# A message-passing layer on one core: the last product in column tiles, with the residual added in transposed form

## Chip, cores and metric

One Trainium2 chip, one of its cores. The metric is the device time of one execution in microseconds; lower is better. Times quoted from views are from one profiled execution.

## The reference

`x` is 100000 x 64, there are 50000 edges (sorted by `dst`) with 64 attributes each. Cut to what matters:

```python
edge_in = concat([edges, x[dst], x[src]])            # 50000 x 192
new_edges = relu(edge_in @ We1 + be1) @ We2 + be2    # 50000 x 64
agg = segment_sum(new_edges, dst, 100000)
h2 = relu(concat([agg, x]) @ Wn1 + bn1)              # 100000 x 128
new_nodes = h2 @ Wn2 + bn2
out = layernorm(x + new_nodes)                       # each row of 64, eps 1e-5
```

## The kernel before

Edges are worked in 98 groups of 512 (U = 4 tiles of 128), nodes in 98 halves of 1024 (two groups of 512, w = 0 and 1). A pipeline interleaves both: a loop iteration `i` is a pair of steps, s = 0 (even) and s = 1 (odd); step g = 2i + s works edge group g and node half h = g - 5 (LAG = 5). The first and last iterations are unrolled. There are 98 steps with edges (0 to 97), of which the last 93 have nodes too, and five steps (98 to 102) with nodes only. A plan, counted at the start from `dst`, says which rows of the stored messages each half needs; `plan_ready` lets every engine enter the path described here. All five engines run their own instruction streams and wait for one another by semaphores, in an order written out by hand:

- **TensorE**: turns the edge rows (`turn_edges` L714 and L716 in even steps; `pick_receivers` L727 with `turn_senders` L736 in odd ones), then for the former half the second part of the last layer (`new_nodes(h - 1, 1)`, L803), turns x (`turn_x` L785), the hidden layer of the edges (L758 and L764, or L744 to L746 in `hide_picked`), adds x's part to the hidden layer of the nodes (`hide_x` L795, row tiles of 64), the messages of w = 0 (`add_messages` L825), the edges' messages (`message_edges` L776), the messages of w = 1, and the first part of the last layer (`new_nodes(h, 0)`). A float32 product is two records of load and matmul, a transpose one.
- **ScalarE**: copies transposed tiles from PSUM (L955, L956, L962, L963, `copy_nodes` L1002), applies the relus (L971, L974; `relu_nodes` L1008 for w = 0 and at once w = 1), takes the root of the variance (`root_nodes`), stages the ids of gathers (`stage_ids` L929), copies the rows of receivers in the odd step (`halve_receivers` L1071), and issues the stores and the loads of edge rows.
- **VectorE**: `add_nodes` adds x to `ps_new` (L1287) and the bias to the sum (L1291), then statistics (L1295, L1302); `norm_nodes` centers and scales (L1311, L1322); `make_onehots` L1338, `make_picks` L1348, `make_receivers_low` L1354, `make_rec` L1213.
- **GpSimd** gathers rows of x for each group (8 indirect DMAs for an even group, L605 and L609; 4 for an odd one, L614), each group after the former use of its buffer was turned.
- **SyncE** issues 8 loads of message windows (L491), two of x (L380) and the loads of picks and receivers (L460, L453) a step ahead.

In the last layer before, the relu's output is the stationary operand, 128 columns, and the weight of 64 columns moves:

```python
for u in range(U):
    mm = pe.matmul(ps_new[:, (w * U + u) * D:(w * U + u + 1) * D],
                   nhid[:, w, u * P:(u + 1) * P], wn2_sb[:, :], start=True, stop=True)
```

## Time and profile before

| | us |
|---|---|
| median of 3 runs | 923.45 (918.51 to 923.74) |
| the profiled execution | 924.15 |
| its span on the core | 922.4 |
| mean granted TensorE clock | 0.988 of full speed |
| TensorE matmuls busy | 882.3 |
| VectorE busy | 775.4 |
| GpSimd busy | 615.4 |
| ScalarE busy | 448.4 |

The span is what the engines' records cover, the profiled time has 1.7 us more around it. Busy times overlap between engines. PEld is TensorE's weight load, which overlaps the matmuls; its start times follow one another in a steady rhythm and are used here as TensorE's clockwork.

### The profile page before, as it was taken

To read this page: it belongs to the slowest core of one execution; us is meant where nothing else is said; L and a number is where in the kernel's file an instruction comes from. 1 tells how busy PE (TensorE), PEld (TensorE's weight loads), DVE (VectorE), ACT (ScalarE), POOL (GpSimd) and SP (SyncE) were. 2 spreads that over 40 slices of the span, in tenths; PEclk is the share of its full clock that TensorE was granted. 3 is DMA by queue.
4 is the path that set the end of the run, shared out by engine and by line. 5 is a ranking of instruction groups with operands and counts; after the bars stand their busy time and mean duration, and the time that the engine had idled before them with its cause. 6 is when DMAs were issued, how large, how long until landed. Compare 5 with 4: busy or idle time off the path is not lost.

```text
span 922.4 us, 30212 instructions
## 1 busy us (share of the span) xinstructions
PE 882.3 (96%) x7789; PEld 794.3 (86%) x7789; DVE 775.4 (84%) x2818; ACT 448.4 (49%) x888; POOL 615.4 (67%) x604
## 2 busy tenths in 40 slices
PE   2779999999999999999999999999999999999985
PEld 2568998998998998999999899899899899899885
DVE  7326988888988988888888888898898898888887
ACT  1224545545554555555555554554555455555432
POOL 6676777777677677677767767767767767777300
PEclk9969999999999999999999999999999999999998
DMA  4477899899989989889989889988989989989763
GB/s 107 103 179 171 221 219 233 225 218 242 222 222 236 222 219 235 224 218 233 225 220 235 226 223 229 228 221 224 230 223 224 235 221 221 235 224 227 194 157 96
DMA packets 384826, 195.25 MB, mean 212 GB/s; under 512 B 186377, under 2 KB 362561, under 8 KB 384801
## 3 DMA queue, kind: packets, MB, share of 16 engines
q1 hardware_dynamic: 253447, 110.84, 51.0%
q10 hardware_dynamic: 112538, 64.83, 23.4%
q0 software_dynamic: 18816, 19.31, 10.4%
q8 instruction: 9, 0.15, 0.1%
q14 instruction: 16, 0.13, 0.0%
HBM read 143.04 MB, written 51.80 MB: 211 GB/s over the span
## 4 chain that ended last, share of the span: by engine, by line
PE 92%; DVE 5%; issue 2%; ACT 0%; DMA 0%; ACTq 0%; DVEq 0%; SPq 0%
PE ps_nh L825 20%; PE ps_new L803 17%; PE ps_nh L795 10%; PE ps_msg L776 9%; PE ps_s L727 7%; PE ps_eh L744 5%; PE ps_node L785 5%; PE ps_eh L764 3%; PE ps_eh L758 3%; PE ps_er L736 3%; PE ps_er L714 2%; PE ps_s L758 2%; PE ps_eh L745 1%; PE ps_eh L746 1%; PE ps_s L716 1%
## 5 line engine op out<-in xcount | busy, mean ns | idle before, releaser
L605 POOL DMA_INDIRECT edge_recv<-in_x,gather_ids x196 | 198.1, 1011 | 125.7 <-PE ps_s L716 74.2
L609 POOL DMA_INDIRECT sender<-in_x,gather_ids x196 | 214.1, 1092 | 59.7 <-issue 47.2
L614 POOL DMA_INDIRECT edge_recv<-in_x,gather_ids x196 | 201.3, 1027 | 62.1 <-issue 61.5
L825 PE MATMUL ps_nh<-onehot,windows 128*128 128x128 f32 x1568 | 216.3, 281 | 0.0
L825 PEld LDWEIGHTS ps_nh<-onehot,windows 128*128 128x128 f32 x1568 | 189.9, 191 | 11.9
L803 PE MATMUL ps_new<-wn_sb,nhid 128*128 128x64 f32 x1568 | 196.7, 269 | 0.9 <-ACT nhid L1008 0.3
L1008 ACT ACTIVATE nhid<-ps_nh,bn_c 128x512 f32<-128x512 f32 x196 | 134.4, 687 | 129.6 <-PE ps_nh L825 124.5
L803 PEld LDWEIGHTS ps_new<-wn_sb,nhid 128*128 128x128 f32 x1568 | 190.2, 192 | 1.9 <-ACT nhid L1008 1.8
L1287 DVE TENSOR_TENSOR y<-ps_new,xt 128x512 f32<-128x512 f32 x98 | 67.3, 687 | 63.2 <-PE ps_new L803 63.1
L1338 DVE TENSOR_TENSOR onehot<-place,in_block 128x1024 f32<-128x1024 f32 x98 | 119.9, 1223 | 0.0
L795 PEld LDWEIGHTS ps_nh<-node_t,wn_xx 64*128 64x128 f32 x1568 | 95.4, 188 | 21.6 <-issue 17.0
L795 PE MATMUL ps_nh<-node_t,wn_xx 64*128 64x128 f32 x1568 | 109.2, 279 | 3.4 <-ACT node_t L1002 3.4
L1295 DVE BATCH_NORM_STATS2 stats<-y 128x6 f32<-128x64 f32 x784 | 108.9, 212 | 3.3
L776 PE MATMUL ps_msg<-we2n,ehid 128*128 128x128 f32 x784 | 107.2, 281 | 0.7 <-ACT ehid L974 0.7
L776 PEld LDWEIGHTS ps_msg<-we2n,ehid 128*128 128x128 f32 x784 | 98.8, 198 | 0.8 <-ACT ehid L974 0.8
L1213 DVE TENSOR_TENSOR rec<-ps_msg,be2n_b 128x512 f32<-128x512 f32 x98 | 67.0, 683 | 27.0 <-PE ps_msg L776 20.7
L727 PE MATMUL ps_s<-pick,xparts 128*128 128x128 f32 x588 | 77.8, 283 | 3.8 <-issue 2.8
L1302 DVE BATCH_NORM_AGGREGATE meanvar<-stats 128x2 f32<-128x6 f32 x784 | 63.1, 153 | 18.4 <-DVE stats L1295 15.5
L1002 ACT ACTIVATE node_t<-ps_node 128x512 f32<-128x512 f32 x98 | 58.5, 597 | 40.0 <-PE ps_node L785 26.5
L1322 DVE TENSOR_TENSOR res<-res,rstd 128x512 f32<-128x512 f32 (+1 forms) x99 | 67.9, 686 | 10.2
L727 PEld LDWEIGHTS ps_s<-pick,xparts 128*128 128x128 f32 x588 | 72.0, 198 | 4.5 <-issue 4.5
L962 ACT ACTIVATE recv_t<-ps_s 128x512 fp32r<-128x512 f32 x49 | 29.3, 597 | 87.5 <-PE ps_er L736 87.5
(127 smaller groups left out, 1226.6 us busy)
## 6 DMA issues: line engine op xcount, KB each, us to landing
windows<-messages SPq DMA_DIRECT2D x784, 65.0 KB
messages<-rec ACTq DMA_DIRECT2D x97, 260.0 KB
xt<-in_x SPq DMA_DIRECT2D x195, 128.0 KB
out<-res ACTq DMA_DIRECT2D x97, 256.0 KB
xwin<-in_x SPq DMA_DIRECT2D x196, 96.0 KB
rel_b<-rels SPq DMA_DIRECT2D x49, 256.0 KB
edge_recv<-in_edge_attr ACTq DMA_DIRECT2D x97, 128.0 KB
edge_recv<-in_x,gather_ids POOLq DMA_INDIRECT x392
```

The source lines that it names most:

```text
L605: pool.indirect_dma_start(out=edge_recv[:, s, u, D:2 * D], out_offset=None, in_=x, in_offset=bass.IndirectOffsetOnAxis(ap=gather_ids[:, s, ...
L609: pool.indirect_dma_start(out=sender[:, s, u * D:(u + 1) * D], out_offset=None, in_=x, in_offset=bass.IndirectOffsetOnAxis(ap=gather_ids[: ...
L614: pool.indirect_dma_start(out=edge_recv[:, s, u, D:2 * D], out_offset=None, in_=x, in_offset=bass.IndirectOffsetOnAxis(ap=gather_ids[:, s, ...
L727: pe.matmul(ps_s[:, u * P:(u + 1) * P], xparts[:, u, k, :], pick[:, k, u * P:(u + 1) * P], start=(k == 0), stop=(k == SPAN - 1))
L776: mm = pe.matmul(ps_msg[0:n, u * H:(u + 1) * H], ehid[:, s, u * P:u * P + n], we2n[:, :], start=True, stop=True)
L795: pe.matmul(ps_nh2[w][:, u * P:(u + 1) * P], wn1_xx[w * D:(w + 1) * D, :], node_t[w * D:(w + 1) * D, u * P:(u + 1) * P], start=(u == 0), s ...
L803: mm = pe.matmul(ps_new[:, (w * U + u) * D:(w * U + u + 1) * D], nhid[:, w, u * P:(u + 1) * P], wn2_sb[:, :], start=True, stop=True)
L825: mm = pe.matmul(ps_nh2[w][:, :].rearrange("p (u b r) -> p b u r", u=U, b=U)[:, b, :, :], windows[:, 1 - s, U * w + b, 0:H], onehot[:, 1 - ...
L1008: act.activation(nhid[:, w, :], ps_nh2[w][:, :], ACT.Relu, bias=bn1_c[:, 0:1]).then_inc(n_relu, 1)
L1295: st = dve.bn_stats(stats[:, u, :], by_row[:, u, :])
L1322: dve.tensor_tensor(result[:, r, :], result[:, r, :], rstd[:, r].unsqueeze(2).to_broadcast([P, n, D]), ALU.mult)\
L1338: dve.tensor_tensor(onehot[:, slot, :, :], place[:, :].unsqueeze(1).to_broadcast([P, BLOCKS, P]), in_block[:, slot, :].unsqueeze(2).to_bro ...
```

## The change

- `new_nodes` uses the weight (64 columns) as the stationary operand and moves the relu's output, 128 columns; w = 0 goes to partitions 0 to 63 and w = 1 to 64 to 127 of `ps_msg`. Both parts are done at once, one step later, behind the turning of the edges. The edges' messages use the same bank before and after.
- VectorE adds bias and x in one instruction to this transposed result, from a second buffer of `node_t`, into `sum_t` (`sum_nodes`); TensorE transposes it back into `ps_new` (`turn_back`, 4 transposes per half); the statistics and the centering read `ps_new`, one step later than before (`node_stats(h - 2)`, `norm_nodes(h - 2)`).
- ScalarE does `relu_nodes(h, 1)` last in its step, behind the store, the ids and `halve_receivers`; `root_nodes` comes earlier in the step and for half h - 2.
- VectorE makes `make_rec` ahead of `make_onehots`. The first picks and the first receivers' parts are made ahead of `plan_ready`.
- TensorE does 36 products of the identity ahead of the plan (`stay_warm`) and 20 in step 3 ahead of turning group 4; nothing reads them.
- SyncE loads x first in its step and waits for the transpose of x instead of the addition. The bias is loaded as two columns instead of one broadcast (17 weight loads instead of 16). One more pair of steps is unrolled at the end.

The core of the diff (the general path, the declarations, and functions moved unchanged are left out):

```diff
-        LAST = (NPAIRS - 1 + LAG) // 2
+        LAST = (NPAIRS + 1 + LAG) // 2
...
-                        sp.wait_ge(n_added, h - 1)
+                        sp.wait_ge(n_turned, h - 1)
...
+                        if load_next:
+                            load_x(h + 1, s, not (half_is(i, s, -1) or half_is(i, s, 0)))
...
-                        if load_next:
-                            load_x(h + 1, s, not (half_is(i, s, -1) or half_is(i, s, 0)))
...
+            def stay_warm(bank, n):
+                for k in range(n):
+                    pe.matmul(bank[:, (k % U) * P:(k % U + 1) * P], ident[:, :], ident[:, :], start=True, stop=True)
             pe.wait_ge(s_const2, 3)
+            stay_warm(ps_er, 36)
             plan_count()
...
-            def new_nodes(h, w, first):
-                pe.wait_ge(n_relu, 2 * h + w + 1)
-                if w == 0 and not first:
-                    pe.wait_ge(n_added, h)
+                                  node_t[w * D:(w + 1) * D, slot, u * P:(u + 1) * P], start=(u == 0), stop=False)
+            def new_nodes(h):
+                pe.wait_ge(n_relu, 2 * h + 2)
                 for u in range(U):
-                    mm = pe.matmul(ps_new[:, (w * U + u) * D:(w * U + u + 1) * D],
-                                   nhid[:, w, u * P:(u + 1) * P], wn2_sb[:, :], start=True, stop=True)
+                    for w in range(2):
+                        mm = pe.matmul(ps_msg[w * D:(w + 1) * D, u * P:(u + 1) * P], wn2_sb[:, :],
+                                       nhid[:, w, u * P:(u + 1) * P], start=True, stop=True)
                 mm.then_inc(n_new, 1)
+            def turn_back(h, first):
+                pe.wait_ge(n_summed, h + 1)
+                if not first:
+                    pe.wait_ge(n_centered, h)
+                for u in range(U):
+                    t = pe.transpose(ps_new[:, u * P:(u + 1) * P], sum_t[:, u * P:(u + 1) * P], ident[:, :])
+                t.then_inc(n_back, 1)
...
                         if has_half(i, s, -1):
-                            new_nodes(h - 1, 1, False)
+                            pe.wait_ge(rec_made, 2 * i + s if edges_too else EG)
+                            new_nodes(h - 1)
...
                         if turned_ahead(i + s, 1 - s):
+                            if 2 * i + s == 3:
+                                stay_warm(ps_new, 20)
                             turn_group(i + s, 1 - s)
                         if edges_too:
+                            if has_half(i, s, -1):
+                                pe.wait_ge(n_summed, h)
                             message_edges(i, s)
+                        if has_half(i, s, -1):
+                            turn_back(h - 1, half_is(i, s, 1))
                         if nodes_too:
                             add_messages(i, s, 1)
-                            new_nodes(h, 0, first)
-                fast_pairs(pe, step)
+                fast_pairs(pe, step, behind=1)
...
-            def copy_nodes(h, first):
+            def copy_nodes(h, slot, first):
                 act.wait_ge(n_turned, h + 1)
                 if not first:
-                    act.wait_ge(n_hidden, 2 * h)
-                act.activation(node_t[:, :], ps_node[:, :], ACT.Copy).then_inc(node_copied, 1)
-            def relu_nodes(q, w, first):
-                act.wait_ge(n_hidden, q + 1)
+                    act.wait_ge(n_hidden, 2 * h - 2)
+                    act.wait_ge(n_summed, h - 1)
+                act.activation(node_t[:, slot, :], ps_node[:, :], ACT.Copy).then_inc(node_copied, 1)
+            def relu_nodes(h, w, first):
+                act.wait_ge(n_hidden, 2 * h + w + 1)
                 if not first:
-                    act.wait_ge(n_new, q - 1)
+                    act.wait_ge(n_new, h)
...
+            act.activation(we1_rr_hi[:, :], we1_rr[:, :], ACT.Copy).then_inc(rr_high, 1)
             copy_edges(0, 0)
+            halve_receivers(0)
             relu_edges(0, 0)
...
+                            copy_nodes(h, 1 - s, first or half_is(i, s, 1))
+                        if has_half(i, s, -2):
+                            root_nodes(h - 2, half_is(i, s, 2))
...
-                        if has_half(i, s, -1):
-                            root_nodes(h - 1, half_is(i, s, 1))
                         if nodes_too:
-                            relu_nodes(2 * h, 0, first)
-                            relu_nodes(2 * h + 1, 1, first)
+                            relu_nodes(h, 0, first)
                         if has_half(i, s, -2):
                             store_half(h - 2, 1 - s)
                         if edges_too:
                             stage_ahead_fast(i, s)
-                        if s == 0 and is_first(i):
-                            halve_receivers(0)
                         if s == 1 and has_edges(i + 1):
                             halve_receivers(i + 1)
-                fast_pairs(act, step, ahead=1, behind=1)
+                        if nodes_too:
+                            relu_nodes(h, 1, first)
+                fast_pairs(act, step, ahead=1, behind=2)
...
+            dve.wait_ge(spotted, 1)
+            make_picks(0)
+            make_receivers_low(0)
             dve.wait_ge(faults_summed, 1)
             dve.tensor_scalar(general[:, :], ps_faults, 1.0, None, ALU.min).then_inc(plan_ready, 1)
             dve.wait_ge(s_weights, 16 * NWEIGHTS)
             dve.wait_ge(we2_ready, 1)
+            dve.wait_ge(rr_high, 1)
+            dve.tensor_tensor(we1_rr_lo[:, :], we1_rr[:, :], we1_rr_hi[:, :], ALU.subtract).then_inc(rr_low, 1)
+            dve.wait_ge(placed, 2)
             dve.wait_ge(first_ids_in, 32)
...
-            def add_nodes(h, slot, first):
-                by_row = y[:, :, :].rearrange("p w (u d) -> p (w u) d", u=U)
-                dve.wait_ge(n_new, 2 * h + 2)
+            def sum_nodes(h, slot, first):
+                dve.wait_ge(n_new, h + 1)
+                dve.wait_ge(node_copied, h + 1)
                 if not first:
-                    dve.wait_ge(n_centered, h)
-                dve.tensor_tensor(y[:, :, :].rearrange("p w (u d) -> p w u d", u=U),
-                                  ps_new[:, :].rearrange("p (w u d) -> p w u d", w=2, u=U),
-                                  xt[:, slot, :, :, :].rearrange("p u w d -> p w u d"), ALU.add).then_inc(n_added, 1)
-                dve.wait_ge(n_added, h + 1)
-                dve.tensor_tensor(by_row, by_row, bn2_b[:, :].unsqueeze(1).to_broadcast([P, 2 * U, D]), ALU.add)\
-                   .then_inc(n_biased, 1)
-                dve.wait_ge(n_biased, h + 1)
+                    dve.wait_ge(n_back, h)
+                dve.scalar_tensor_tensor(out=sum_t[:, :], in0=ps_msg[:, :], scalar=bn2_c[:, 0:1], in1=node_t[:, slot, :],
+                                         op0=ALU.add, op1=ALU.add).then_inc(n_summed, 1)
+            def node_stats(h, first):
+                dve.wait_ge(n_back, h + 1)
                 for u in range(2 * U):
-                    st = dve.bn_stats(stats[:, u, :], by_row[:, u, :])
+                    st = dve.bn_stats(stats[:, u, :], ps_new[:, u * D:(u + 1) * D])
...
-                by_row = y[:, :, :].rearrange("p w (u d) -> p (w u) d", u=U)
-                result = res[:, 2 * slot:2 * slot + 2, :].rearrange("p w (u d) -> p (w u) d", u=U)
+                result = res[:, 2 * slot:2 * slot + 2, :].rearrange("p w (u d) -> p u w d", u=U)
                 if not is_first(use):
                     dve.wait_ge(res_out[slot], 16 * use)
                 dve.wait_ge(n_aggr, h + 1)
-                dve.tensor_tensor(result, by_row, meanvar[:, :, 0:1].to_broadcast([P, 2 * U, D]), ALU.subtract)\
-                   .then_inc(n_centered, 1)
+                dve.tensor_tensor(result, ps_new[:, :].rearrange("p (u w d) -> p u w d", u=U, w=2),
+                                  meanvar[:, :, 0].rearrange("p (u w) -> p u w", u=U).unsqueeze(3)
+                                  .to_broadcast([P, U, 2, D]), ALU.subtract).then_inc(n_centered, 1)
...
                         if has_edges(i):
                             note_receivers(i, s)
+                        if has_half(i, s, -2):
+                            node_stats(h - 2, half_is(i, s, 2))
                         if has_half(i, s, -1):
-                            add_nodes(h - 1, s, half_is(i, s, 1))
-                        if s == 0 and has_edges(i):
+                            sum_nodes(h - 1, s, half_is(i, s, 1))
+                        if s == 0 and has_edges(i) and not is_first(i):
                             make_receivers_low(i)
                         if s == 1 and has_edges(i + 1):
                             make_picks(i + 1)
-                        if has_half(i, s, -1):
-                            norm_nodes(h - 1, s, i - 3)
+                        if has_half(i, s, -2):
+                            norm_nodes(h - 2, 1 - s, i - 4 + s)
+                        if has_edges(i):
+                            make_rec(i, s)
                         if has_half(i, s, 1):
                             make_onehots(h + 1, s, i - 2)
-                        if has_edges(i):
-                            make_rec(i, s)
-                fast_pairs(dve, step, behind=1)
+                fast_pairs(dve, step, behind=2)
```

## Rows read from the trace of the kernel before

**Rows 1.** The page's part on busy time: us, share, instructions.

```profile
PE 882.3 (96%) x7789; PEld 794.3 (86%) x7789; DVE 775.4 (84%) x2818; ACT 448.4 (49%) x888; POOL 615.4 (67%) x604
```

**Rows 2.** Timeline, weight loads (PEld), one iteration: start us, us, engine, line, operation.

```profile
503.00 0.97 PEld L803 LDWEIGHTS ps_new<-wn_sb,nhid 128*128 128x128 f32 x8
503.89 1.42 PEld L727 LDWEIGHTS ps_s<-pick,xparts 128*128 128x128 f32 x12
...
505.65 0.97 PEld L803 LDWEIGHTS ps_new<-wn_sb,nhid 128*128 128x128 f32 x8
506.49 0.48 PEld L785 LDWEIGHTS ps_node<-ident,xt 128*128 128x128 f32 x4
507.09 0.30 PEld L744 LDWEIGHTS ps_eh<-edge_recv_t,we_es 128*128 128x128 f32 x2
...
508.60 0.97 PEld L795 LDWEIGHTS ps_nh<-node_t,wn_xx 64*128 64x128 f32 x16 [0.35 <-issue]
509.69 0.97 PEld L825 LDWEIGHTS ps_nh<-onehot,windows 128*128 128x128 f32 x8
...
512.37 0.97 PEld L803 LDWEIGHTS ps_new<-wn_sb,nhid 128*128 128x128 f32 x8
513.21 0.48 PEld L714 LDWEIGHTS ps_er<-ident,edge_recv 128*128 128x128 f32 x4
...
513.87 0.97 PEld L803 LDWEIGHTS ps_new<-wn_sb,nhid 128*128 128x128 f32 x8
514.71 0.47 PEld L785 LDWEIGHTS ps_node<-ident,xt 128*128 128x128 f32 x4
515.23 0.30 PEld L758 LDWEIGHTS ps_eh<-edge_recv_t,we_er 128*128 128x128 f32 x2
...
521.40 0.30 PEld L727 LDWEIGHTS ps_s<-pick,xparts 128*128 128x128 f32 x2
```

**Rows 3.** The same timeline, ScalarE.

```profile
503.31 0.69 ACT L1008 ACTIVATE nhid<-ps_nh,bn_c 128x512 f32<-128x512 f32 x1 [1.02 <-PE ps_nh L825]
...
506.45 0.59 ACT L963 ACTIVATE edge_recv_t<-ps_er 128x512 f32<-128x512 f32 x1
```

**Rows 4.** Waits of SyncE's queue, 101 to 870 us: us in total, times, longest.

```profile
SPq L489 <- PE ps_nh L825: 8.6, 33, 1.2
```

**Rows 5.** Groups of instructions, whole span: busy us, mean ns, idle before.

```profile
L1291 DVE TENSOR_TENSOR y<-y,bn_b 128x512 f32<-128x512 f32 x98 | 67.8, 692 | 3.4
...
L1071 ACT ACTIVATE xparts<-xwin 128x768 fp32r<-128x768 f32 x49 | 41.3, 843 | 0.0
```

**Rows 6.** Waits of VectorE, 101 to 870 us.

```profile
DVE y L1287 <- PE ps_new L803: 56.1, 44, 1.4
```

**Rows 7.** Timeline of the start, GpSimd, ScalarE and weight loads.

```profile
36.14 1.01 POOL L614 DMA_INDIRECT edge_recv<-in_x,gather_ids  x1 [2.61 <-issue]
...
50.28 1.16 POOL L609 DMA_INDIRECT sender<-in_x,gather_ids  x1 [0.31 <-issue]
...
53.97 0.21 ACT L929 ACTIVATE gather_ids<-end_ids 128x8 int32<-128x8 int32 x1 [2.40 <-DMA sender<-in_x,gather_ids]
...
62.34 2.63 PEld L727 LDWEIGHTS ps_s<-pick,xparts 128*128 128x128 f32 x12 [1.30 <-issue]
...
66.50 0.94 POOL L609 DMA_INDIRECT sender<-in_x,gather_ids  x1 [0.30 <-issue]
...
75.21 0.48 PEld L714 LDWEIGHTS ps_er<-ident,edge_recv 128*128 128x128 f32 x4
```

**Rows 8.** Stretches: length, busy us of PE, PEld, DVE, ACT, POOL; clock; DMA; GB/s.

```profile
52.90:70.00 17.10, 14.05 (x57) 11.78 (x57) 5.25 (x14) 4.43 (x10) 13.35 (x13) 0.50 0.71 173
```

**Rows 9.** Timeline of the tail, weight loads.

```profile
889.86 0.97 PEld L795 LDWEIGHTS ps_nh<-node_t,wn_xx 64*128 64x128 f32 x16 [0.93 <-ACT node_t L1002]
...
896.29 0.97 PEld L795 LDWEIGHTS ps_nh<-node_t,wn_xx 64*128 64x128 f32 x16 [0.93 <-ACT node_t L1002]
...
912.58 1.86 PEld L803 LDWEIGHTS ps_new<-wn_sb,nhid 128*128 128x128 f32 x16 [0.51 <-ACT nhid L1008]
```

89 lines of the change are left out of this document (42 added, 47 removed).

## The prediction

> **What bounds the kernel now.** I read the page first: the weight loads of TensorE are busy 794.3 us and its matmuls 882.3 us of 922.4 us, ScalarE 49% [rows 1]. Then the timeline of one loop iteration, which is a pair of steps, an odd one (s=1) from 503.89 us and an even one (s=0) from 513.21 us [rows 2]. The reader is to see that each group of weight loads starts where the one before it ends, with no wait for another engine but two short ones, so the period of 17.51 us (503.89 to 521.40) is a sum of TensorE's own work. Eight full-width loads with their matmuls take 0.89 us (503.00 to 503.89), 0.11 us each. Third, who waits between 101 and 870 us: VectorE waits 56.1 us in 44 pairs for the products that the change rewrites [rows 6], 1.3 us per pair; SyncE's queue waits only 8.6 us [rows 4], 0.2 us per pair. So SyncE issues DMAs for nearly all of the period: about 17.3 us per pair is a floor that a faster TensorE runs into. Outside the 46 pairs from 75.21 to 880 us lie a start of 75 us, part of it at half clock, and a tail of five steps without edges.
>
> **The last layer, TensorE's part.** Removed per pair: four groups of L803 of 0.89, 0.84, 0.84 and 0.84 us [rows 2], sum 3.41 us. Added: two groups of 16 half-width loads (64 columns each, two column tiles), and two groups of four transposes. A transpose group is 0.45 us (four of the six loads from 513.21 to 513.87, 0.11 each), so 0.90 us per pair. Of column tiles the trace of before has none that repeats. The nearest row is the row-tiled group at L795: 16 loads in 1.09 us (508.60 to 509.69) where 16 full-width ones would take 1.78 us. Its pairs run side by side (8 x 0.11 = 0.89), and 0.20 us are left for leaving the tiled mode. Bounds for one group: 1.09 us if column tiles overlap as row tiles do, 1.78 + 0.20 = 1.98 us if they don't. I take 1.09: the same two-at-a-time form. Entering the tiled mode costs between 0 and another 0.20 us; I take 0.20 where TensorE has no stall to hide it.
>
> The Trainium skill (TensorEngine Tiling (Array Packing), sections Stationary-Streaming Swap + Column Tiling and Key Properties) says that swapping the operands and using two column tiles gives up to twice the rate when the free dimension is 64, and that a change of the mode drains the engine. By it two groups are 2 x 1.09 plus entries, as taken; only the run can show it for columns, while the 0.20 us behind the row-tiled group agrees with the drain.
>
> **The second relu behind other work.** New: all 16 matmuls of a half wait for both relus, and stand at the head of the next step, behind only the turning of the edges. The second relu needs the last message product. It starts 0.31 us after the next group's first load (503.00 to 503.31 [rows 2, 3]) and takes 0.69 us; a group released by ScalarE starts 0.05 us after it (copy ends at 506.45 + 0.59 = 507.04, L744 at 507.09). So the new group can't start before 0.31 + 0.69 + 0.05 = 1.05 us into a step. In the odd step 1.76 us of picks and turns (503.89 to 505.65) cover it. In the even step the cover is 0.66 us (513.21 to 513.87): a new stall of 0.39 us, which hides the entry there. Formerly one L803 group stood in between.
>
> A wait goes: after turn_x (0.45 us of work) TensorE now waits for ScalarE's copies, 0.60 - 0.45 = 0.15 us in the odd step (506.49 to 507.09) and 0.52 - 0.45 = 0.07 in the even one (514.71 to 515.23); with the longer group in front, 0.22 us per pair vanish.
>
> Sum per pair: + 2 x 1.09 + 0.20 + 0.39 + 0.90 - 3.41 - 0.22 = +0.04 us. A half-width load may be shorter than 0.11 us and save some 0.05 at each entry, so I take 0 +- 0.15 us: over 46 pairs 0, between -6.4 us (the floor of SyncE, 0.14 us below the period) and +7. The gain of the tiles is eaten by the transposes, the mode change and the relu.
>
> **The other engines.** VectorE loses the bias add of 692 ns [rows 5], 1.4 us per pair on top of 1.3 us of waits, and its statistics come one step later, so nothing waits there. ScalarE puts the store, the ids and, in the odd step, the 0.84 us copy of L1071 before the second relu. The first relu ends 1.00 us (0.31 + 0.69) into the 2.23 us that TensorE needs for messages, transposes and messages (0.89 + 0.45 + 0.89); the second can start at 2.23 + 0.31 = 2.54. Into these 1.54 us go ids of 0.21 [rows 7] and the copy, 1.05 us: 0.5 us are to spare. SyncE and GpSimd issue the same DMAs; moving the x loads ahead of the windows only shifts 1.2 us of issue. The wait of the x load is for an older transpose, so it never blocks. The 17th weight and the early picks hide under the gathers.
>
> **The start.** Here GpSimd paces. Gathers of group 3 start at 36.14 after 2.61 us idle, those of group 4 end at 50.28 + 1.16 = 51.44 and have landed at 53.97 [rows 7]; groups 5 and 6 follow in 16.0 us (to 67.44), and TensorE reaches group 6 only at 75.21, since from 52.9 to 70 us it has the lower clock, 0.50 (1.2 GHz) [rows 8]: the picks take 2.63 us at 62.34 where 1.42 are normal [rows 2, 7]. With picks and the high part made ahead of the branch, and 36 dummy products from 2.7 us on (72 loads; even at 0.22 us each, twice 0.11, 15.4 us, at the full clock 8 us), the idle 2.61 us and perhaps 1 us more (small products at the full clock ahead of the second gathers, an estimate) go, so group 4 has landed 2.6 to 3.7 us earlier, at 50.3 to 51.4. If the 20 dummies before it keep the clock at 2.4 GHz, the rest is set by the gathers: 16.0 + 2.5 us behind the end of group 4's gathers, group 6 begins at 66.3 to 67.3 instead of 75.21. Gain 8 to 9 us; I take 8. If the clock still falls, only the first 3 us stay.
>
> **The tail.** Its period is 6.43 us (L795 at 889.86 and 896.29 [rows 9]). The new chain is group 1.09, turn_x 0.45, copy 0.31 + 0.59 + 0.05 (latencies as above), hide_x 1.09, messages 0.89, transposes 0.45, messages 0.89, relu 1.05 = 6.86 us: +0.43 x 5 = +2.2 us. Behind it the last half takes about 0.7 us more: its group of 1.09 replaces 1.86, the bias add goes, but the former half's normalisation and a turn back (0.7 + 0.45 plus waits) come in between. (Before, 9.8 us lay between 912.58 and the span's end.) Tail: +2.9 us.
>
> **Sum.** 0 - 8 + 2.9 = about -5 to -6 us with the slightly shorter loads; I take -6. The profiled execution is 924.15 us (span 922.4 plus 1.7 around it), 0.7 above the median of 923.45: 924.15 - 6 - 0.7 = 917.5 us.
>
> **Rivals.**
> - Column tiles don't overlap: 0.89 us more per group, 98 groups, +87 less what stalls hide (0.39 x 48 = 19): 985 to 1000 us. For: no repeated column tile in the trace. Against: L795. Chance 0.07.
> - ScalarE is late with the second relu in the odd step, a slower result: it stands behind a store that waits for the normalised half, ids that wait for gathers, and a copy that waits for x rows. From the point at which the 0.5 us to spare are used up, each further us goes on TensorE in full, since nothing covers the even step that follows: 0.5 us past it in every pair is +23 us, 940 us. (The relu that an odd step waits for has the 0.71 us by which 1.76 exceeds 1.05, and no copy ahead.) For: three waits in one queue with DMAs behind two. Against: ScalarE is 49% busy [rows 1]. Chance 0.15.
> - The clock still falls in the start: -3 instead of -8, 922 us. For: TensorE waits for gathers several times before 50 us. Chance 0.15.
> - TensorE gains more than I count (entries free, short loads) and meets the SyncE floor: -6.4 - 9 + 2 = -13.4 us, 924.15 - 13.4 - 0.7 = 910 us. Chance 0.18.
> - As forecast, 914 to 921 us: 0.45.
>
> **How the numbers follow.** One per cent, 9 us, is about what a measurement of this kernel can tell from no change. Faster by over 1% (under 914.2): the floor case and the lower edge of the forecast, 0.28. Slower by over 1% (over 932.7): the tiles, most of the ScalarE case, and a little for a wait not seen, 0.20. Within: 0.52. The range leaves out the tile case and part of the late relu: 908 to 936; the likeliest case alone is 914 to 921.
>
> **What would show it.** Steps right: an iteration of 17.4 to 17.6 us; a group of the last layer about 1.09 us with 16 loads; in even steps a wait of about 0.4 us of TensorE for nhid; a clock of 1.0 from 50 to 70 us and group 6 turned at 66 to 68 us; tail steps near 6.8 us. Wrong: a column-tiled group near 2 us, a wait for nhid in odd steps, waits for the sums of VectorE, or an iteration under 17.3 us.

## The result

| | before | after |
|---|---|---|
| median, us | 920.98 (918.28 to 923.74, 4 runs) | 932.87 (931.81 to 934.98, 4 runs) |
| span of the profiled execution, us | 922.4 | 930.1 |

The ratio is 1.0113, with a 95% interval of 1.0079 to 1.0146: slower by a little over 1%. Forecast were 917.5 us and a ratio just under 1, so the direction was wrong, although 932.87 lies inside the range of 908 to 936. The four runs of the kernel before that go with this result are 3 to 4 us faster at the median than its runs beside the later experiments (924.2 to 925.3 us), against which the loss would be nearer 0.9%.

Between the two spans (+7.7 us) the difference splits at two points of the loop, the first picks of group 7 and the last picks of all. The first come at 76.50 us instead of 83.33 (-6.8 us), the last at 875.96 instead of 871.69, and what follows takes 3.4 us more. So the start gains 6.8, the loop loses 11.1 and the tail loses 3.4 us. Over the 45 iterations between these two points the mean period is 17.77 us instead of 17.52. It was forecast unchanged; this is the term that failed.

**Profile after.** From the page, busy time and the chain of work that ended last. In the first row TensorE is less busy than in [rows 1], 870.1 instead of 882.3 us, in a span that is longer:

```profile
PE 870.1 (94%) x8293; PEld 756.0 (81%) x8293; DVE 707.5 (76%) x2720; ACT 436.1 (47%) x888; POOL 617.4 (66%) x604
...
SPq 56%; issue 19%; PE 18%; DMA 2%; ACT 2%; DVE 2%; POOL 0%; ACTq 0%; DVEq 0%; POOLq 0%
```

The second row says who held the end: SyncE's queue (SPq) with 56% of the span. In the kernel before it was TensorE (PE):

```profile
PE 92%; DVE 5%; issue 2%; ACT 0%; DMA 0%; ACTq 0%; DVEq 0%; SPq 0%
```

The waits between 101 and 870 us say the same from the other side (us in total, times, longest); SyncE's row answers to [rows 4], where it was 8.6 us:

```profile
SPq L490 <- PE ps_nh L840: 0.8, 1, 0.8
...
ACT xparts L1092 <- DMA xwin<-in_x: 42.7, 42, 1.5
PEld ps_msg L810 <- ACT nhid L1034: 37.8, 43, 1.4
```

SyncE hardly waits any more (0.8 us in all): it issues DMAs all the time, and the others wait for what it loads. The timeline of the weight loads, one iteration, beside [rows 2]:

```profile
505.59 0.85 PEld L810 LDWEIGHTS ps_msg<-nhid,wn_sb 128*64 128x64 f32 x16 [0.17 <-issue]
506.62 0.42 PEld L792 LDWEIGHTS ps_node<-ident,xt 128*128 128x128 f32 x4 [0.17 <-issue]
...
511.41 0.47 PEld L819 LDWEIGHTS ps_new<-ident,sum_t 128*128 128x128 f32 x4
511.85 0.97 PEld L840 LDWEIGHTS ps_nh<-onehot,windows 128*128 128x128 f32 x8
...
514.24 0.85 PEld L810 LDWEIGHTS ps_msg<-nhid,wn_sb 128*64 128x64 f32 x16 [0.81 <-ACT nhid L1034]
515.26 0.42 PEld L792 LDWEIGHTS ps_node<-ident,xt 128*128 128x128 f32 x4 [0.17 <-issue]
```

A column-tiled group of 16 half-width loads takes 1.03 and 1.02 us to the start of the next group (505.59 to 506.62, 514.24 to 515.26), the 0.17 us of idle time behind it included, a group of four transposes 0.44 (511.41 to 511.85). The one long stall is the 0.81 us ahead of the even step's group, 0.88 us on average (37.8 / 43), where 0.39 was forecast. ScalarE's timeline shows where it comes from:

```profile
511.58 0.21 ACT L954 ACTIVATE gather_ids<-end_ids 128x8 int32 x1
512.76 0.84 ACT L1092 ACTIVATE xparts<-xwin 128x768 fp32r<-128x768 f32 x1 [0.98 <-DMA xwin<-in_x]
513.51 0.67 ACT L1034 ACTIVATE nhid<-ps_nh,bn_c 128x512 f32<-128x512 f32 x1
```

ScalarE stands idle for 0.98 us ahead of the copy of the x windows, whose rows have not landed, and the second relu, now queued behind this copy, starts late. These rows were issued by SyncE. The reader can follow one chain: SyncE late, windows late, copy late, relu late, TensorE late.

**SyncE's own time.** Ahead of the windows of a half SyncE makes a register load: one instruction that reads the eight starts of the windows from SBUF into its registers, from which the addresses of the DMAs are made. Timeline of SyncE's queue, after (the register loads have no row in this view; they lie in the gaps ahead of the x loads and windows), and behind it the records of the register load of window starts in the same stretch (ns min/median/max):

```profile
499.54 0.33 SPq L461 DMA_DIRECT2D rel_b<-rels  x1
501.08 1.34 SPq L380 DMA_DIRECT2D xt<-in_x  x2
503.05 4.19 SPq L492 DMA_DIRECT2D windows<-messages  x8
507.94 2.04 SPq L454 DMA_DIRECT2D xwin<-in_x  x4
511.29 1.33 SPq L380 DMA_DIRECT2D xt<-in_x  x2
...
L480 SPq TENSOR_LOAD <-starts_row x3: 522/792/874, 500.0 to 518.0; - x3
```

The same record of the kernel before:

```profile
L479 SPq TENSOR_LOAD <-starts_row x3: 522/526/528, 500.5 to 518.2; - x3
```

Of the two register loads per pair, the one of the odd step took 0.55 us on average before (0.53 in most iterations) and the other 0.53. After, the odd step's takes 0.60 to 1.49 us, 0.88 on average over the loop, and the other still 0.53: +0.33 us. The instruction behind SyncE's wait for the stored record (L515) comes 0.09 us later than before. Before, SyncE waited 0.20 us in a pair (8.8 us in 44 pairs: [rows 4] and one wait of 0.2 us more), which leaves 17.32 us of work; 17.32 + 0.42 = 17.74 us, beside the new period of 17.77. The DMA issues themselves cost the same (0.56 us for an x load, 0.34 for a window).

**Start and tail.** Stretch 52.90 to 70.00 us, answering to [rows 8], and weight loads of the start and the tail, answering to [rows 7] and [rows 9]:

```profile
52.90:70.00 17.10, 13.36 (x116) 11.25 (x115) 7.29 (x16) 7.19 (x16) 13.64 (x12) 1.00 0.80 192
...
67.75 0.42 PEld L721 LDWEIGHTS ps_er<-ident,edge_recv 128*128 128x128 f32 x4 [1.24 <-issue]
76.50 1.42 PEld L734 LDWEIGHTS ps_s<-pick,xparts 128*128 128x128 f32 x12
...
895.38 0.97 PEld L802 LDWEIGHTS ps_nh<-node_t,wn_xx 64*128 64x128 f32 x16 [0.93 <-ACT node_t L1028]
902.20 0.97 PEld L802 LDWEIGHTS ps_nh<-node_t,wn_xx 64*128 64x128 f32 x16 [0.93 <-ACT node_t L1028]
```

The clock stays at 1.00 (2.4 GHz), group 6 is turned at 67.75 us instead of 75.21, and a tail step takes 6.82 us (895.38 to 902.20).

### The profile page after: what moved, and what is told of

Its sections match the earlier page's. It is cut to its first block, busy times and chain, and to the rows that moved or that the text cites. A ratio compares the mean times of both kernels' runs of the same rounds, so it can differ in the third digit from the quotient of the medians.

```text
span 930.1 us, 31109 instructions
## 1 busy us (share of the span) xinstructions
PE 870.1 (94%) x8293; PEld 756.0 (81%) x8293; DVE 707.5 (76%) x2720; ACT 436.1 (47%) x888; POOL 617.4 (66%) x604
## 4 chain that ended last, share of the span: by engine, by line
SPq 56%; issue 19%; PE 18%; DMA 2%; ACT 2%; DVE 2%; POOL 0%; ACTq 0%; DVEq 0%; POOLq 0%
SPq L492 27%; SPq L380 10%; SPq L454 7%; SPq L480 6%; PE ps_nh L840 4%; PE ps_msg L810 2%; PE ps_nh L802 2%; SPq L461 2%; PE ps_msg L783 2%; SPq L446 2%; PE ps_s L734 1%; DMA xwin<-in_x 1%; PE ps_node L792 1%; ACT nhid L1034 1%; PE ps_eh L751 1%
## 5 line engine op out<-in xcount | busy, mean ns | idle before, releaser
L606 POOL DMA_INDIRECT edge_recv<-in_x,gather_ids x196 | 201.3, 1027 | 129.4 <-PE ps_s L723 77.4
L615 POOL DMA_INDIRECT edge_recv<-in_x,gather_ids x196 | 208.6, 1064 | 60.1 <-issue 58.3
L610 POOL DMA_INDIRECT sender<-in_x,gather_ids x196 | 205.6, 1049 | 59.7 <-issue 59.4
L810 PE MATMUL ps_msg<-nhid,wn_sb 128*64 128x128 f32 x1568 | 107.2, 279 | 33.9 <-ACT nhid L1034 33.7
L810 PEld LDWEIGHTS ps_msg<-nhid,wn_sb 128*64 128x64 f32 x1568 | 83.8, 136 | 53.5 <-ACT nhid L1034 38.2
L802 PEld LDWEIGHTS ps_nh<-node_t,wn_xx 64*128 64x128 f32 x1568 | 95.4, 188 | 21.9 <-issue 17.3
L1339 DVE BATCH_NORM_STATS2 stats<-ps_new 128x6 f32<-128x64 f32 x784 | 111.8, 215 | 1.6 <-PE ps_new L819 1.6
L1346 DVE BATCH_NORM_AGGREGATE meanvar<-stats 128x2 f32<-128x6 f32 x784 | 63.1, 153 | 20.7 <-issue 11.5
L1333 DVE SCALAR_TENSOR_TENSOR sum_t<-ps_msg,bn_c,node_t 128x512 f32<-128x512 f32 x98 | 71.8, 733 | 5.7 <-PE ps_msg L810 4.5
L1305 DVE TENSOR_SCALAR pick<-rel_b,spot 128x512 fp32r<-128x512 f32 x147 | 66.2, 504 | 2.4 <-PE ps_er L743 2.4
```

The costliest lines, as they stand in the source:

```text
L606: pool.indirect_dma_start(out=edge_recv[:, s, u, D:2 * D], out_offset=None, in_=x, in_offset=bass.IndirectOffsetOnAxis(ap=gather_ids[:, s, ...
L610: pool.indirect_dma_start(out=sender[:, s, u * D:(u + 1) * D], out_offset=None, in_=x, in_offset=bass.IndirectOffsetOnAxis(ap=gather_ids[: ...
L615: pool.indirect_dma_start(out=edge_recv[:, s, u, D:2 * D], out_offset=None, in_=x, in_offset=bass.IndirectOffsetOnAxis(ap=gather_ids[:, s, ...
L802: pe.matmul(ps_nh2[w][:, u * P:(u + 1) * P], wn1_xx[w * D:(w + 1) * D, :], node_t[w * D:(w + 1) * D, slot, u * P:(u + 1) * P], start=(u == ...
L810: mm = pe.matmul(ps_msg[w * D:(w + 1) * D, u * P:(u + 1) * P], wn2_sb[:, :], nhid[:, w, u * P:(u + 1) * P], start=True, stop=True)
L1339: st = dve.bn_stats(stats[:, u, :], ps_new[:, u * D:(u + 1) * D])
```

## The experiments

Two theories stood against each other. **SyncE**: its issue of DMAs and register loads fills the period, and everything late follows from that. **ScalarE**: the second relu behind store, ids and copy is late by itself (a rival of the prediction), and costs TensorE the 0.5 us per pair. A third question came up on the way: is the new last layer worth anything where neither of them holds it? In the expectations of the first three experiments theory A is SyncE's and theory B says that TensorE's new work, the late relu included, makes the loop slow by itself; in "relus together" and "x load on ScalarE" theory one is SyncE's and theory two the late relu's.

The kernel before was run beside every set; its median there was between 924.2 and 925.3 us, so the ratios are what to compare. "Period" is the mean distance of the first picks' weight loads from one iteration to the next, from group 7 to the last group with picks, in the profiled execution. Five more runs, all reported below, are not in the table.

| run | us | ratio to before (95%) | period | SyncE waits, 101 to 870 us |
|---|---|---|---|---|
| before | | 1 | 17.52 | 8.8 |
| after | 932.87 | 1.011 (1.008 to 1.015) | 17.77 | 0.8 |
| x loads last | 924.74 | 1.000 (0.998 to 1.003) | 17.61 | 1.3 |
| rel_b first | 933.08 | 1.009 (1.007 to 1.012) | 17.77 | none |
| before, x loads first | 1244.91 | 1.348 (1.344 to 1.353) | 24.18 | 201.9 |
| before, new start | 916.71 | 0.993 (0.990 to 0.995) | 17.54 | 12.0 |
| no dummies | 939.21 | 1.014 (1.011 to 1.017) | 17.86 | none |
| relus together | 928.88 | 1.005 (1.003 to 1.007) | 17.68 | 1.1 |
| x load on ScalarE | 913.87 | 0.988 (0.985 to 0.991) | 17.32 | 31.4 |
| same, x turned first | 903.69 | 0.977 (0.973 to 0.980) | 17.19 | 61.3 |
| edge rows later | 923.94 | 1.001 (0.998 to 1.003) | 17.61 | 0.7 |
| before, new start, one x load | 917.57 | 0.992 (0.990 to 0.993) | 17.51 | 33.9 |
| one x load | 913.42 | 0.987 (0.984 to 0.989) | 17.36 | 52.8 |
| one x load, x turned first | 901.22 | 0.975 (0.973 to 0.977) | 17.20 | 56.6 |

**x loads last.** The changed kernel with SyncE's x loads back at their old place.

```diff
-                        if load_next:
-                            load_x(h + 1, s, ...)
                         if s == 0 and ...:
                             ...
                                 load_receivers(i + 1)
+                        if load_next:
+                            load_x(h + 1, s, ...)
```

> The changed kernel with SyncE's loads of x put back behind its other loads; everything else as changed. Theory A (SyncE's instruction stream is the bound of the loop: its register load of the window starts, 0.53 us behind the loads of x, takes 0.83 us or more behind the load of picks, and one gap grows by 0.1 us): SyncE's own work falls from 17.76 to about 17.4 us per pair, the period to 17.4 to 17.5 us, the time to 917 to 920 us. Theory B (column tiles, transposes and the late second relu on TensorE make the loop slow by themselves): the period stays near 17.76 us and the time at 931 to 933 us.

924.74 us, between the two expectations. The order alone is worth 8 us, two thirds of the loss in the loop. The windows are issued earlier by the two x loads, ScalarE waits 31.5 us for them instead of 42.7, and the slow register load has a mean of 0.68 instead of 0.88 us. SyncE still hardly rests (1.3 us of waits in all), so the period is not the old one. From one register load of the odd step to the next its iterations take 17.55 us here and 17.78 in the changed kernel; without what the two register loads take beyond 0.53 us each it is 17.40 and 17.41. The register loads are thus nearly all of the difference.

**rel_b first.** The load of picks' rows ahead of the windows, so that the register load of the odd step no longer follows it.

```diff
                         if load_next:
+                            if has_edges(i + 1) and s == 0: load_places(i + 1)
                             load_windows(...)
-                        if has_edges(i + 1):
-                            if s == 0: load_places(i + 1)
-                            else: load_receivers(i + 1)
+                        if has_edges(i + 1) and s == 1: load_receivers(i + 1)
```

> The changed kernel with the load of picks moved from behind the window loads to ahead of them; the loads of x stay first. Theory A: the register load now stands behind window loads and takes 0.53 us again, period 17.4 to 17.5 us, time 917 to 921 us. Theory C (it is not SyncE's throughput but that windows and receivers' rows are issued later by the x loads ahead of them): nothing changes, 931 to 933 us. Theory B: no change either.

933.08 us, no effect; the register load stays at 0.88 us. What stands ahead of it on SyncE is not what slows it, and the 917 to 921 us expected by theory A are missed. Since the register load did not change, this run does not tell the two theories apart.

**Before, x loads first.** The kernel before with only the order of SyncE's step changed; its wait for VectorE's addition stays.

```diff
+                        if load_next:
+                            load_x(h + 1, s, ...)      # waits for n_added
                         ...
-                        if load_next:
-                            load_x(h + 1, s, ...)
```

> The kernel before with one part of the change alone: the loads of x first in SyncE's step (its wait for the addition stays). Theory A: the register load grows as in the changed kernel, the period goes from 17.52 to 17.75 us, 46 pairs give +10 us: 930 to 933 us. Theory B: no change, 920 to 922 us.

1244.91 us. Waits of SyncE's queue:

```profile
SPq L380 <- DVE y L1287: 201.9, 64, 6.6
```

In the old kernel the x buffer is free only after the addition, late in a step, and the wait at the head of SyncE's order blocks the windows behind it. The new place of the x loads depends on the change, which frees x at the transposes. This run misses both expectations by far, and it does not show the register load growing with the order: in these slower iterations it took 0.52 us in both steps.

**Before, new start.** The kernel before with the picks, the receivers' parts and both runs of dummy products of the new start.

```diff
+            stay_warm(ps_er, 36)
...
+                            if 2 * i + s == 3:
+                                stay_warm(ps_new, 20)
...
+            halve_receivers(0)     # ScalarE, ahead of the branch
+            make_picks(0); make_receivers_low(0)     # VectorE, likewise
```

> The kernel before with the parts of the change that touch only the start: 36 and 20 dummy products, the first picks and the first receivers' parts ahead of the branch. From the two traces (the picks of group 7 begin at 76.5 us after and 83.3 before) it gains 6 to 8 us: 913 to 915 us, with the loop at 17.52 us. Rival: the gain of the start depends on the new order of TensorE and is under 3 us: 918 to 921 us.

916.71 us, 0.8% under before. The picks of group 7 start at 74.71 us instead of 83.33, and the period is the old one. So the forecast of the start was right (8 us), and 1.8 us of it are already lost again in the changed kernel by 76.50; whether its slower steps, which have begun there, take them is not shown.

**No dummies.** The changed kernel without the two runs of dummies.

```diff
-            stay_warm(ps_er, 36)
-                                stay_warm(ps_new, 20)
```

> The changed kernel without its two runs of dummy products (36 and 20); all else stays. If they are what keeps TensorE's clock up, the granted clock between 52.9 and 70 us falls from 1.00 to about 0.5 as in the kernel before, the picks of group 7 start 3 to 5 us later than 76.50 us, and the time is 936 to 938 us instead of 932.9. If the earlier picks alone keep the clock up (the rival), the clock stays 1.00 and the time is 932 to 934.

939.21 us, 6 us more than with them and 1 us above what was expected. The stretches 20.00 to 52.90 and 52.90 to 70.00 us (clock is the third figure from the end), without dummies:

```profile
20.00:52.90 32.90, 22.94 (x116) 17.50 (x116) 11.65 (x37) 10.35 (x25) 24.26 (x25) 0.98 0.65 156
52.90:70.00 17.10, 15.19 (x86) 12.87 (x85) 5.20 (x11) 4.79 (x11) 12.67 (x14) 0.64 0.65 152
```

With them:

```profile
20.00:52.90 32.90, 27.67 (x155) 22.52 (x154) 11.97 (x34) 10.45 (x25) 23.70 (x25) 0.70 0.59 146
```

The dummies don't hold the clock up from the first product on: with them it is low before 40 us, where the gathers pace the work, and full from 52.9 us, where TensorE has to catch up. They move the slow stretch to where it costs less. Of the 7.4 us between the two spans, 2.8 are there at group 7 (79.31 against 76.50) and 4.4 come in the loop. SyncE's register load of the odd step took 0.96 us on average in this run instead of 0.88, 3.8 us over 45 iterations; why it did is open.

**Relus together.** ScalarE's order undone: the second relu right behind the first.

```diff
                         if nodes_too:
-                            relu_nodes(h, 0, first)
+                            for w in range(2):
+                                relu_nodes(h, w, first)
                         ...
-                        if nodes_too:
-                            relu_nodes(h, 1, first)
```

> The changed kernel with ScalarE's second relu put back right behind the first, ahead of the store, the ids and the copy of the x windows. Theory one, SyncE's issue of DMAs sets the period (17.79 us): TensorE's wait for nhid in even steps goes back from 0.88 to about 0.4 us per pair, but the wait only moves to another place, the period stays 17.7 to 17.8 and the time 930 to 935 us. Theory two, the late relu sets it: the period falls by the 0.5 us of the late relu to about 17.3 and the time to 908 to 915 us. In between (half of it): 920 to 925.

928.88 us: 4 us less, not the 20 of the ScalarE theory, and 1 us under what SyncE's expected. The register load of the odd step took 0.80 us on average here instead of 0.88, which is the 0.09 us of the period. Weight loads in the even step:

```profile
511.29 0.85 PEld L810 LDWEIGHTS ps_msg<-nhid,wn_sb 128*64 128x64 f32 x16 [0.36 <-ACT nhid L1034]
513.13 0.30 PEld L765 LDWEIGHTS ps_eh<-edge_recv_t,we_er 128*128 128x128 f32 x2 [0.40 <-ACT edge_recv_t L981]
```

The stall for the relu is 0.36 us, the 0.39 of the forecast, but a new one of 0.40 us appears behind it: the copy of the turned edges now stands behind the late copy of the windows. The wait for the most part moved.

**x load on ScalarE.** One of the two x loads of a step goes to ScalarE, behind its copy of the turned x.

```diff
# SyncE
-                    load_x_of_half(sp, h, slot)
+                    load_x_quarter(sp, h, slot, 0)
...
# ScalarE, behind copy_nodes
+                        if has_half(i, s, 1):
+                            load_x_quarter(act, h + 1, s, 1)
```

> The changed kernel with one of the two loads of x rows per step issued by ScalarE instead of SyncE (behind its copy of the turned x), the same bytes. Theory one, SyncE's issue of DMAs sets the period: its work falls by two DMAs, from 17.76 to about 16.6 us per pair, it begins to wait, and TensorE sets the period at 17.3 to 17.5; over 46 pairs 13 to 22 us less, 911 to 920 us. Theory two, ScalarE's relu or the transfers themselves set it: ScalarE gets 2 more DMAs per pair, the bytes stay, so the period stays 17.8 or gets longer, 930 to 945 us.

913.87 us, 19 less than the changed kernel, with the same bytes and ScalarE's relu order kept. Waits of TensorE's loads and of SyncE's queue:

```profile
PEld ps_msg L816 <- ACT nhid L1040: 16.8, 43, 1.3
...
SPq L496 <- PE ps_nh L846: 30.7, 46, 2.9
```

SyncE waits again, and TensorE's stall for the relu is 0.39 us per pair (16.8 / 43) with the relu still behind store, ids and copy. ScalarE's order costs nothing beyond the forecast 0.39. The ScalarE theory falls and SyncE's holds.

**Same, x turned first.** TensorE turns x ahead of the last layer's products.

```diff
+                        if nodes_too:
+                            ...
+                            turn_x(h, 1 - s, first)
                         if has_half(i, s, -1):
                             ...
                             new_nodes(h - 1)
-                        if nodes_too:
-                            ...
-                            turn_x(h, 1 - s, first)
```

> As the kernel with one load of x rows on ScalarE, and TensorE turns x (four transposes, 0.45 us) ahead of the last layer's products instead of behind them, in both steps. If with SyncE relieved TensorE and its stall for nhid in even steps (0.39 us by my estimate, 0.88 measured in the changed kernel) set the period, 0.39 to 0.45 us per pair go: 17.0 us, 18 to 21 us less than that kernel, 892 to 902 us, unless SyncE's 16.6 plus waits or VectorE take over. If SyncE is not the bound and another thing is, the time is that of the kernel with the load moved, within 3 us.

903.69 us. The 0.45 us of transposes cover the stall; the weight loads of the loop have no wait for ScalarE's relu left, and in the steady stretch each period is 17.16 us:

```profile
516.53 0.47 PEld L798 LDWEIGHTS ps_node<-ident,xt 128*128 128x128 f32 x4
517.16 0.85 PEld L816 LDWEIGHTS ps_msg<-nhid,wn_sb 128*64 128x64 f32 x16 [0.17 <-issue]
```

The time is 2 us above the range I gave, since I expected the 0.39 in full and the period fell by 0.11 in the steady stretch (17.27 to 17.16). The stall had hidden the entry into the column tiles, which now shows: from the transposes to the group it is 0.63 us (516.53 to 517.16), 0.44 for four transposes and 0.19 for the entry. And in both steps the transposes of x take these 0.44 us, where behind a column group they took 0.39. The rest of the 10 us came in the start and the tail.

**Before with an x load on ScalarE** (and the new start).

```diff
                         if nodes_too:
                             relu_nodes(2 * h, 0, first)
                             relu_nodes(2 * h + 1, 1, first)
+                        if has_half(i, s, 1):
+                            act.wait_ge(n_added, h)     # but for the first two
+                            load_x_quarter(act, h + 1, s, 1)
```

> The kernel before with the start of the changed one (early picks, dummies) and, new, one of the two loads of x rows per step on ScalarE, behind its second relu; the old last layer stays. Theory one: in the kernel before TensorE's own work set the period of 17.52 us and SyncE had only 0.14 us per pair to spare, so relieving SyncE brings 0 to 0.15 us per pair, 910 to 917 us beside the 916.7 of the kernel with the new start alone. The new last layer with the same relief has a period of 17.30, so it should be up to 0.2 us per pair better than this one. Theory two: SyncE already set the period before; then this kernel falls to a period of 17.2 or less and 898 to 905 us, and the new last layer is worth nothing at all.

986.97 us, ratio 1.068 (1.063 to 1.073), outside both theories. The waits show why:

```profile
PE ps_node L797 <- DMA xt<-in_x: 49.3, 52, 1.4
```

Behind the addition and ScalarE's two relus the x rows come too late for the next step. The question about the old last layer stays open here.

**Before with the register load made twice.**

```diff
                         if load_next:
+                            first_edges(h + 1)
                             first = first_edges(h + 1)
```

> The kernel before with the register load of the window starts made twice per step on SyncE: 2 more loads per pair, 1.05 us of SyncE's time, no transfer to SBUF more. If SyncE stood 0.14 us below the period, 0.9 us per pair go on the time in full: period 18.4, 921 + 41 = 960 to 966 us. If SyncE's time is hidden by more than that (it runs ahead of TensorE, its queue is deep), the time is 921 to 930 us.

923.52 us, ratio 1.000. The trace has one such load per step, as before: the unused one was never there. It tells nothing of SyncE.

**Register load behind the x loads.**

```diff
-                            first = first_edges(h + 1)
-                        if load_next:
                             load_x(h + 1, s, ...)
+                        if load_next:
+                            first = first_edges(h + 1)
```

> The changed kernel with the register load of the window starts behind the loads of x rows instead of ahead of them; the same instructions on SyncE. In the changed kernel one of the two register loads per pair takes 0.88 us on average where both took 0.53 before. If what runs beside it at that point of the iteration slows it, it falls back to about 0.53 us, SyncE's work to 17.4 and the period to 17.45 to 17.6 us, 918 to 926 us. If it is slow because it follows the load of picks or rel_b, or waits for something of its own, it stays 0.8 to 0.9 us, the period 17.8 and the time 930 to 935 us.

926.49 us (918.63 to 933.15, 10 runs), ratio 1.001 (0.997 to 1.004, without the longest run), between the two expectations. More than half of its iterations take 17.26 to 17.5 us, others up to 18.98, and SyncE waits 1.7 us in all. Register loads of up to 1.5 us still occur in the long ones, in either step; without what they take beyond 0.53 us SyncE's iterations take 17.40 us here, as in the changed kernel. In the changed kernel the 43 register loads of the loop that ran beside ScalarE's issue of the edge rows, all in odd steps, took 0.88 us on average, the other 44 0.53.

**Edge rows later.** This issue moved behind ScalarE's first node relu.

```diff
-                        if has_edges(i + 1) and ...:
-                            load_rows(i + 1, s)
                         if nodes_too:
                             relu_nodes(h, 0, first)
+                        if has_edges(i + 1) and ...:
+                            load_rows(i + 1, s)
```

> The changed kernel with ScalarE's load of the edge rows issued behind the first relu of the nodes instead of ahead of it; nothing on SyncE changes. In the traces so far SyncE's register loads that run beside this issue take 0.88 us on average, the others 0.57. If ScalarE's DMA issue is what slows them, both register loads take about 0.53 us, SyncE's work falls to 17.3 to 17.4 us per pair and the time to 912 to 922 us. If the neighbourhood is a coincidence and something else slows them (the relu of the edges, a transfer), one of them stays at 0.8 to 0.9 us and the time is 928 to 935 us.

923.94 us, 9 less than the changed kernel, between the two expectations. The register load of the odd step falls to 0.68 us on average, while the even step's rises from 0.52 to 0.58, and ScalarE waits 2.8 us for the windows instead of 42.7. Most iterations are back at 17.3 us, about every fifth is 18 to 19. The neighbour may have a part in it, but slow loads without it remain (up to 1.3 us), and in the old kernel with rel_b on ScalarE, the next run, 37 register loads beside this issue took 0.52 us. What slows them is not settled.

**rel_b on ScalarE**, in the kernel before with the new start, and in the changed one.

```diff
# SyncE
-                            if s == 0:
-                                load_places(i + 1)
# ScalarE, odd step, behind the copies of the turned edges
+                            act.wait_ge(pick_made, i + 1)
+                            act.dma_start(rel_b[:, :], ...).then_inc(rel_in, 16)
```

> The kernel before with the new start and with the one DMA of rel_b per pair issued by ScalarE instead of SyncE (behind its copy of the picked rows); the old last layer stays. SyncE loses 0.5 us per pair. If TensorE's own work set the old period of 17.52, it stays at 17.4 to 17.52 and the time is 911 to 917 us beside the 916.7 of the kernel with the new start alone. If SyncE held the old kernel as well, the period falls to 17.2 or less and the time to 898 to 905.

> The changed kernel with the one DMA of rel_b per pair issued by ScalarE instead of SyncE. SyncE's work falls by 0.5 us, to 17.26 with one slow register load and 16.9 without. Theory: the period becomes TensorE's, the 17.3 us of the kernel with an x load on ScalarE; 913 to 918 us, about the same as the old last layer with the same relief, within 4 us, as the forecast of +0.04 us per pair for the last layer says. Rival: the x rows or windows come late as soon as SyncE is near its floor, 920 to 930 us.

1014.51 us (ratio 1.098) and 1065.26 us (1.155), both outside what was expected. VectorE's picks wait for the rows; in the first of the two:

```profile
519.23 1.28 DVE L1287 TENSOR_SCALAR pick<-rel_b,spot 128x512 fp32r<-128x512 f32 x3 [2.58 <-DMA rel_b<-rels]
```

The load was issued at 513.95 us there, 5.3 us ahead; on SyncE it goes out at 516.12 for picks at 527.61, 11.5 us ahead. On ScalarE I had put it behind copies that need the former picks, so picks, copy, load and picks became a ring of 20 us. The place was wrong; old and new last layer can't be compared by these two.

**One x load per step**, in the kernel before with the new start, and in the changed one. The two DMAs of a half become one on SyncE, same rows, same place in each kernel's order.

```diff
-                    load_x_of_half(sp, h, slot)
+                        sp.dma_start(xt[:, slot, :, :, :],
+                            x[bass.ds(h * HALF, HALF), :].rearrange("(w p u) d -> p u w d", w=2, u=U))\
+                          .then_inc(x_in[slot], 16)
```

> The kernel before with the new start, and the two loads of x rows per step joined into one DMA on SyncE (same rows, same place in the order); the old last layer stays. SyncE issues 2 DMAs per pair fewer. If TensorE's own work set the old period of 17.52 us, it stays 17.35 to 17.52 and the time is 909 to 917 us (the new start alone: 916.7). If SyncE held the old kernel too, the period falls to 17.2 or less and the time to 898 to 905. If the joined load is slower to land, TensorE waits for its x rows, which is late in this kernel (issued only after VectorE's addition): over 925.

> The changed kernel with the two loads of x rows per step joined into one DMA on SyncE. If SyncE sets the changed kernel's period, it falls from 17.79 to the 17.30 of the kernel with one x load on ScalarE: 911 to 916 us, and within 4 us of the old last layer with the same relief, as the forecast for the last layer says. If what mattered there was the place of the load and not SyncE's work, it stays at 928 to 935.

917.57 us and 913.42 us. In the old kernel SyncE now waits (33.9 us in all) and the period does not change: 17.51, the time that of the new start alone (916.71). TensorE's work set the kernel before, as read. The changed kernel with the same relief gets 19.5 us faster and is 4 us ahead of the old layer. SyncE's longest waits in the old and in the changed kernel, then the changed kernel's chain and waits:

```profile
SPq L489 <- PE ps_nh L836: 32.7, 65, 1.3
SPq L490 <- PE ps_nh L845: 52.1, 46, 3.0
...
PE 87%; ACT 5%; SPq 2%; issue 2%; DVE 2%; DMA 1%; POOL 0%; ACTq 0%; DVEq 0%; POOLq 0%
...
ACT xparts L1097 <- DMA xwin<-in_x: 4.3, 12, 1.9
PEld ps_msg L815 <- ACT nhid L1039: 17.4, 43, 2.1
```

TensorE has the chain again, ScalarE waits 4.3 us for windows instead of 42.7, and TensorE 0.40 us per pair for the relu. The steady period is 17.27 us.

**One x load, x turned first.** Both together.

> The same with x turned ahead of the last layer's products in both steps, so that the second relu has 0.45 us more cover in the even step. TensorE then waits for nothing and its own work sets the period: 17.16 us as with the load on ScalarE, 900 to 905 us. If instead SyncE's slow register load (up to 1.5 us) comes back into play, 905 to 912.

901.22 us, ratio 0.975 (0.973 to 0.977): the best version found, 16 us better than the old layer with the same start and the same relief, 4 of them by the layer itself and 12 by turning x first, which was not tried with the old layer. The steady period is 17.16 us.

## Why the prediction was wrong

- **The step that failed** is in "The other engines": "SyncE and GpSimd issue the same DMAs; moving the x loads ahead of the windows only shifts 1.2 us of issue", costed at nothing. What was there to cover it is the distance from SyncE's time to the period: 0.2 us per pair by [rows 4], for which the sum of the rival with the floor took 0.14. The shift changed SyncE's own time: the register load of the odd step went from 0.55 to 0.88 us, and an instruction behind a wait came 0.09 us later. 0.42 us less 0.20 us of cover is +0.22 us per pair, 0.25 were measured (17.77 against 17.52), and 45 pairs of it are the 11.1 us found in the loop. Put back, the order gave 8 us of them (x loads last). Which unit makes the register load slow was not found.
- **The floor was read right and used wrong.** "About 17.3 us per pair" is what SyncE needed before (17.32 by its waits), and in the changed kernel it needs 17.41 even without the excess of the slow register loads. I used it only as a limit on a gain, the floor case, and never as a queue in which any added delay would come out in full.
- **The ScalarE rival** named the right place, a relu behind a copy that waits for x rows, and 940 us for 0.5 us of lateness per pair. The stall was indeed 0.5 us above the forecast (0.88 against 0.39): the 0.5 us that the prediction had to spare in ScalarE's queue left out the copy's wait for its x rows, 1.0 us on average (42.7 / 42). It cost 0.25 us of period and not 0.5, since the rest of TensorE's work had become 0.24 us shorter (below). But it was a symptom: with SyncE relieved the same order of ScalarE gives 0.39, and with the order undone and SyncE not relieved only 4 us come back. The sign I gave for it, a wait for nhid in odd steps, didn't appear, since the late relu is the one that the even step waits for.
- **The column tiles** overlap. Forecast 1.09 us for a group, 1.03 measured; transposes 0.45 and 0.44. The rival that they don't is out. 16 half-width loads in 1.03 us stand for the 1.78 us of 16 full-width ones (2 x 0.89), 1.7 times the rate with the exit inside, and 1.5 times with the 0.19 us of entry ahead of it. The Trainium skill (TensorEngine Tiling (Array Packing), Theoretical Speedup and Stationary-Streaming Swap + Column Tiling) says up to twice the rate for a free dimension of 64, with which this agrees. The 0.17 us of idle time ahead of a column group and behind it (505.59, 506.62) agree with its rule (Key Properties) that a change of the mode drains the engine.
- **TensorE's sum** of +0.04 us per pair was too high. With SyncE relieved the new layer's period is 17.27 and the old one's 17.52: -0.25. The rows of the kernel with one x load say where the forecast missed:

```profile
514.64 0.85 PEld L815 LDWEIGHTS ps_msg<-nhid,wn_sb 128*64 128x64 f32 x16 [0.17 <-issue]
515.67 0.42 PEld L797 LDWEIGHTS ps_node<-ident,xt 128*128 128x128 f32 x4 [0.17 <-issue]
516.06 0.30 PEld L756 LDWEIGHTS ps_eh<-edge_recv_t,we_es 128*128 128x128 f32 x2
...
522.84 0.85 PEld L815 LDWEIGHTS ps_msg<-nhid,wn_sb 128*64 128x64 f32 x16 [0.36 <-ACT nhid L1039]
523.87 0.42 PEld L797 LDWEIGHTS ps_node<-ident,xt 128*128 128x128 f32 x4 [0.17 <-issue]
524.25 0.30 PEld L770 LDWEIGHTS ps_eh<-edge_recv_t,we_er 128*128 128x128 f32 x2
```

  The two groups at 1.03 instead of 1.09 give 0.12 us. Turning x takes 0.39 and 0.38 us to the next group, where before it took 0.60 and 0.52 [rows 2]: 0.35 us vanish instead of the 0.22 forecast, 0.13 more. The entry (0.19), the stall (0.39) and the turning back (0.88) came as forecast, and the terms add up to -0.24.
- **The start**: 8 us forecast, 8.6 at group 7 in the old kernel with the new start, 6.8 in the changed one. Clock 1.00 and group 6 at 67.75 (forecast 66.3 to 67.3). The dummies were needed, but with them the clock is low from 20 to 40 us and full only after that.
- **The tail**: 6.86 us per step forecast, 6.82 measured; 2.9 us in all, 3.4 measured.

With the start (-6.8) and the tail (+3.4) as they are and TensorE's sum at -0.25 the change would have given 45 x -0.25 - 3.4 = -15 us; the kernel with one x load came to -10 beside the profiled span of before (912.2 against 922.4). The difference lies mostly in the first two iterations behind group 7, which take 17.9 and 20.7 us there.

## What to carry to other kernels

An engine that only issues DMAs can be the second bound without being in any busy row: add up its instructions for one period, register loads and branches with them, and compare with the period. When its spare time is a per cent of the period, a new order of its instructions has a price, and so has every queue that then waits for its loads. Before an order on a waiting engine is blamed, give the engine that feeds it some room: here one DMA fewer per step turned a change that cost 1.1% into a gain of 1.3% (0.8% of it from the new start, which the old layer can have too), and into 2.5% once the remaining stall was covered by work that was there anyway.

## What the runs showed of the hardware

- SyncE's register load from SBUF took 0.52 us at best and up to 1.5 us in the same program. In the changed kernel the 43 that ran beside ScalarE's issue of the edge rows took 0.88 us on average and the other 44 0.53, yet in the old kernel with rel_b on ScalarE 37 that did so took 0.52. In the kernel "before, new start, one x load", in which SyncE waits anyway, it takes 1.33 us on average in the odd step and costs nothing.
- One DMA with four dimensions in its source, 1024 rows of 256 bytes, is issued in 0.64 us where two of 512 rows take 0.56 us each, and the time of the kernel before doesn't change by it (917.57 against 916.71 us).
- TensorE's granted clock was low from 20 to 40 us (0.51, nearly all of it at 1.2 GHz) behind a run of 36 dummy products and full from 40 to 70 us; without them it was 1.00 to 40 us and 0.64 from 52.9 to 70 us.
